# Attention: the values product moved between the two score units of a key block, the query-major units moved last, and a new order of the queue's transfers

## The chip, the cores and the metric

The kernel runs on one core of one Trainium2 chip. A time is device microseconds (us) of one execution. The profile is of one execution, taken by the hardware profiler; PE is TensorE's matmuls, PEld its weight loads, DVE is VectorE, ACT is ScalarE, POOL is GpSimd and SP is SyncE, which only issues transfers here.

## The reference, cut to what matters

The program is a two-layer block on 4 x 1024 tokens of 256 features. The first layer has a selective scan and a routed expert part. The second has an attention of 16 heads of 16 features with a linear position bias (ALiBi), whose result is added to that of a capacity-limited expert part. The change lies in the attention alone:

```python
q, k, v = (qkv[:, :, 0], qkv[:, :, 1], qkv[:, :, 2])
scores = jnp.einsum('bqhd,bkhd->bhqk', q, k) / math.sqrt(head_dim)
bias = -jnp.abs(pos[None, :] - pos[:, None]).astype(jnp.float32)
scores = scores + slopes[None, :, None, None] * bias[None, None]
probs = jax.nn.softmax(scores, axis=-1)
out = jnp.einsum('bhqk,bkhd->bqhd', probs, v).reshape(B, L, D)
```

## The kernel before

The attention works on 32 pairs of heads (4 batches, 8 pairs each), one after the other. For each pair the scores are computed twice.

- **Query-major units** (`first`, L1310, matmuls at L1317 and L1323): scores with queries on the partitions, only to find each query's maximum. A pair has 16 such units (8 query blocks by two halves of 512 keys). VectorE reduces each unit to two columns of maxima (`maximum`, L1425, the reduction at L1428). Two units may be in flight: unit u waits for the reduction of unit u - 2 (`s1_read`).
- **Score units** (`second`, L1332, matmuls at L1340 and L1346): the same scores with keys on the partitions and the maximum already subtracted. A key block `kb` (8 in a pair) has two, `half` 0 and 1, each for both heads and 512 queries. ScalarE turns each head's part into exponentials (L1402), so a block has four exponentials: numbers 0 and 1 from half 0, numbers 2 and 3 from half 1. There are three PSUM banks for them, so a score unit waits until the exponential two before it has ended: half 1 of a block waits for exponential 0 of the same block, half 0 of the next block for exponential 2.
- **Values product** (`values`, L1350, matmul at L1359): the exponentials of one key block times the values, eight matmuls added up in bank 6 over the pair's eight blocks. It waits for all four exponentials of its block. At block 0 of a pair it also waits for `o_read`: VectorE must have copied the result of the pair before out of bank 6 (L1466).

In a score unit the half that holds the diagonal (half 0 for blocks 0 to 3, half 1 for blocks 4 to 7) has up to four more matmuls (two ranges, and L1346). It is called long here, the other one short.

TensorE works ahead: in blocks 0 to 3 of pair p it does the query-major units 8 to 15 of pair p + 1, two for each block, and in blocks 4 to 7 the units 0 to 7 of pair p + 2 (`ahead`, L1180). `scores` (L1363) and the loop at L1380 set the order in a block: half 0, two query-major units, half 1, values product of the block before.

VectorE's order is written out at L1458: for pair p the reductions of blocks 1 to 7, then two additions of routed expert rows (`add_expert_rows`, L1414), then the two reductions that belong to block 0 of pair p + 1, and after them the copy of pair p's result (L1466). After block 3 it also negates the finished maxima and transposes them (L1430 to L1440, `turned`).

SyncE issues all transfers in one order (L1193 to L1247). `load(p)` is 13 transfers with the stacked queries, keys and bias rows of one pair, into a ring of four buffers. `maxima(p)` is 8 small transfers that write the transposed maxima into the query stack, after `turned`; half 0 of the pair's block 0 waits for them (`max_loaded`). `store(p)` is 8 transfers of the pair's result, after the copy (`o_read`). Before, a turn of the loop is: maxima of pair p + 1; wait until all values products of pair p are done; load of pair p + 4; store of pair p. The first four loads are issued ahead of the loop, with the maxima of pair 0 after the second.

Of the kernel before, what the change touches and what calls it, by code (L numbers as in the profile page):

```python
# [1120 lines left out]
QT = SEQ // P  # L1121
PAIRS = BATCH * HEADS // 2
RING = 4
# [9 lines left out]
def attention(nc, signals, X, v, q_dram, k_dram, bias_dram, o_dram, s_dram, route, y_dram, w, const):  # L1133
# [3 lines left out]
    with phase(nc, signals) as stack:  # L1137
# [42 lines left out]
        def ahead(kb, more):  # L1180

            at = [(1, u) for u in range(LEAD, UNITS)] + [(2, u) for u in range(LEAD)]
            return [(d, u) for d, u in at[2 * kb:2 * kb + 2] if d <= more]
# [9 lines left out]
        @block.sync  # L1193
        def _(sp):
            sp.dma_start(tri_q[:].rearrange("p a q -> p (a q)"), w["tri_by_query"]).then_inc(tables_loaded, 16)
            for s in range(RING):
                for h in range(2):
                    sp.dma_start(qs[s][head_rows(h, PART_ROWS, BIAS_ROWS), :], bias_dram[SLOPES * K_ROWS:, :]).then_inc(tables_loaded, 16)

            def load(p, s):  # L1200
                both_sides = lambda ap: ap.rearrange("o d t -> (o d) t").unsqueeze(1).to_broadcast([HD, 2, SEQ])
                for h in range(2):
                    bh = bass.ds(p * 2 + h, 1)
                    sp.dma_start(qs[s][head_rows(h, 0, 2 * HD), :], q_dram[0, bh].to_broadcast([2, HD, SEQ])).then_inc(stack_loaded[s], 16)
                    sp.dma_start(qs[s][head_rows(h, 2 * HD, HD), :], q_dram[1, bh].rearrange("o d t -> (o d) t")).then_inc(stack_loaded[s], 16)
                    for n, part_no in enumerate((0, 1, 0)):
                        sp.dma_start(ks[s][head_rows(h, n * HD, HD), :, :], both_sides(k_dram[part_no, bh])).then_inc(stack_loaded[s], 16)
                    sp.dma_start(ks[s][head_rows(h, PART_ROWS, BIAS_ROWS + MAX_ROWS), :, :],
                                 bias_dram[bass.ds(slope_of(p) * K_ROWS, K_ROWS), :].rearrange("(r a) t -> r a t", a=2)).then_inc(stack_loaded[s], 16)
                sp.dma_start(tri_k[s][:].rearrange("p a q -> p (a q)"),  # L1210
                             w["tri_by_key"][bass.ds(slope_of(p), 1)].rearrange("o p q -> (o p) q")).then_inc(stack_loaded[s], 16)

            def maxima(p, s):
                sp.wait_ge(turned, p + 1)
                for h in range(2):
                    for i in range(4):
                        at = 32 * i + 2 * QT * h
                        dst = qs[s][head_rows(h, FIRST_ROWS, MAX_ROWS), :].rearrange("n (b c) -> n b c", c=P)[:, :, 32 * i:32 * i + 32]
                        sp.dma_start(dst, negT[at:at + 2 * QT, :]).then_inc(max_loaded[s % 2], 16)

            def store(p, s):
                sp.wait_ge(o_read, p + 2)
                for h in range(2):
                    for half in range(2):
                        at = 32 * (2 * half + h)
                        cols = slice(half * 512, (half + 1) * 512)
                        sp.dma_start(o_dram[bass.ds(p * 2 * HD + h * HD, HD), cols], osb[s % 2][at:at + HD, :]).then_inc(o_stored[s % 2], 16)
                        sp.dma_start(s_dram[bass.ds(p * 2 + h, 1), cols], osb[s % 2][at + HD:at + HD + 1, :]).then_inc(o_stored[s % 2], 16)

            for s in range(2):  # L1230
                sp.sem_inc(o_stored[s], STORES)
            for p in range(RING):
                load(p, p)
                if p == 1:
                    maxima(0, 0)

            def body(p, s, turn, more=2):
                if more:
                    maxima(p + 1, (s + 1) % RING)
                if not isinstance(p, int):  # L1240
                    sp.wait_ge(pv_done, p * QT + QT + 2)
                    load(p + RING, s)
                store(p, s)

            over_pairs(sp, body)
            for s in range(2):
                sp.wait_ge(o_stored[s], STORES * (1 + PAIRS // 2))  # L1247
# [57 lines left out]
        def _(pe):  # L1305
# [4 lines left out]
            def first(p, s, u):  # L1310

                qb, half = u // 2, u % 2
                pe.wait_ge(s1_read, reusable(p * UNITS + u))
                for n, (side, a, b) in enumerate(first_ranges(qb, half)):
                    for h in range(2):
                        tile = head_rows(h, 0, FIRST_ROWS)
                        last = T.matmul(ps[:, 2 * half + h, a - half * 512:b - half * 512], qs[s][tile, qb * P:(qb + 1) * P].bitcast(F22),  # L1317
                                        ks[s][tile, side, a:b].bitcast(F22), start=n == 0, stop=True, skip_group_check=True)
                if half == qb // 4:
                    for part_no in range(2):  # L1320
                        for h in range(2):
                            tile = head_rows(h, 0, ROW_TILE)
                            last = T.matmul(ps[:, 2 * half + h, qb % 4 * P:qb % 4 * P + P], tri_q[tile, part_no, :],  # L1323
                                            tri_k[s][tile, part_no, :], start=False, stop=True, skip_group_check=True)
                last.then_inc(s1_done, 1)
# [6 lines left out]
            def second(p, s, kb, half):  # L1332

                u = (kb * 2 + half) * 2
                banks = [SCORE_BANKS[(u + h) % 3] for h in range(2)]
                pe.wait_ge(exp_ready, score_free(p, u + 1))
                for n, (side, a, b) in enumerate(second_ranges(kb, half)):
                    for h in range(2):
                        tile = head_rows(h)
                        last = T.matmul(ps[:, banks[h], a - half * 512:b - half * 512], ks[s][tile, side, kb * P:(kb + 1) * P].bitcast(F22),  # L1340
                                        qs[s][tile, a:b].bitcast(F22), start=n == 0, stop=True, skip_group_check=True)
                if half == kb // 4:
                    for part_no in range(2):
                        for h in range(2):
                            tile = head_rows(h, 0, ROW_TILE)
                            last = T.matmul(ps[:, banks[h], kb % 4 * P:kb % 4 * P + P], tri_k[s][tile, part_no, :],  # L1346
                                            tri_q[tile, part_no, :], start=False, stop=True, skip_group_check=True)
                last.then_inc(s2_done, 1)

            def values(p, s, kb):  # L1350
                n = p * QT + kb
                pe.wait_ge(exp_ready, n * 4 + 4 + EXP_BASE)
                if kb == 0:
                    pe.wait_ge(v_ready, p + 1)
                    pe.wait_ge(o_read, p + 1)
                for half in range(2):
                    for h in range(2):
                        c = 2 * half + h
                        last = T.matmul(ps[32 * c:32 * c + 32, 6, :], vs[s % 2][:, h, kb, :], prob[kb % 2][:, c, :],  # L1359
                                        start=(kb == 0), stop=(kb == QT - 1))  # L1360
                last.then_inc(pv_done, 1)

            def scores(p, s, kb, more):  # L1363

                if kb == 0:
                    pe.wait_ge(max_loaded[s % 2], (p // 2) * MAX_LOADS + MAX_LOADS)
                second(p, s, kb, 0)
                for d, u in ahead(kb, more):
                    if u == 0:
                        pe.wait_ge(stack_loaded[(p + d) % RING], ((p + d) // RING + 1) * STACK_LOADS)  # L1370
                    first(p + d, (p + d) % RING, u)
                second(p, s, kb, 1)

            pe.wait_ge(stack_loaded[0], STACK_LOADS)
            for u in range(UNITS):
                first(0, 0, u)
# [2 lines left out]
                first(1, 1, u)  # L1379
            for p in range(PAIRS):  # L1380
                s, more = p % RING, PAIRS - 1 - p
                for kb in range(QT):
                    scores(p, s, kb, more)
                    if kb > 0:
                        values(p, s, kb - 1)
                    elif p > 0:
                        values(p - 1, (p - 1) % RING, QT - 1)
            values(PAIRS - 1, (PAIRS - 1) % RING, QT - 1)

        @block.scalar  # L1390
# [563 lines left out]
```

## Time and profile before

| | us |
|---|---|
| median of 3 runs | 2018.49 (2015.96 to 2020.32) |
| the profiled execution's own time | 2020.4 |
| its span, first to last instruction | 2018.6 |
| start of the attention's first exponential (L1402) and of its last copy (L1466) | 1196.4 and 1944.3 |

The attention takes some 748 of the 2018.6 us (1944.3 - 1196.4). In a timeline a line is: start in us from the span's start, duration in us, engine, line of the kernel, operation, operands with their shapes, number of instructions merged into the line, and in brackets the idle time of the engine before it with what ended it. A matmul's recorded end includes its way through the array, so the distance between starts says more than durations do.

### The profile page before, as it was taken

The numbers are of one execution on the slowest core, as the hardware profiler recorded it, in microseconds if no ns is written. First come the engines' busy times: TensorE is split into PE (matmuls) and PEld (weight loads), VectorE is DVE, ScalarE is ACT, GpSimd is POOL, SyncE is SP. The second block draws the span as 40 slices with busy tenths as digits, with TensorE's granted clock in tenths as the row PEclk, the third lists the DMA queues.
The fourth block names the chain that finished last, engine by engine and source line by source line (L and its number), as shares of the span: only waits on it lengthen the run. The fifth ranks groups of instructions, "written<-read, shape, count | busy, mean of one in ns | idle before, by whom it ended". The sixth has DMA issues, their size and how long they took to land. (4 is left out here: it accounts for less than half of the span.)

```text
span 2018.6 us, 36657 instructions
## 1 busy us (share of the span) xinstructions
PE 1698.7 (84%) x11472; PEld 1043.8 (52%) x11473; DVE 1163.8 (58%) x1727; ACT 854.9 (42%) x1616; POOL 318.7 (16%) x512
## 2 busy tenths in 40 slices
PE   4449899999997998838699568999999999999946
PEld 4326466666664787723489434444444444444415
DVE  4641222222222577473455277988998988989813
ACT  2212122222222331313344116777777777777730
POOL 0041121121121443000332101111111111111100
PEclk9999899999999999868799859999999999999978
DMA  4152011111112121207544433444344434444126
GB/s 152 39 192 72 29 46 43 47 46 42 46 46 68 56 62 42 76 16 273 202 156 130 92 62 66 82 75 73 71 80 83 80 75 71 74 84 84 24 64 207
DMA packets 108934, 168.01 MB, mean 83 GB/s; under 512 B 22852, under 2 KB 69956, under 8 KB 108460
## 3 DMA queue, kind: packets, MB, share of 16 engines
q1 hardware_dynamic: 98284, 137.87, 26.4%
q0 software_dynamic: 10560, 28.85, 6.2%
q8 instruction: 67, 1.10, 0.2%
q14 instruction: 23, 0.19, 0.0%
HBM read 119.59 MB, written 46.55 MB: 82 GB/s over the span
## 5 line engine op out<-in xcount | busy, mean ns | idle before, releaser
L1402 ACT ACTIVATE prob<-ps_attn 128x512 f32<-128x512 f32 x1024 | 555.9, 595 | 258.9 <-PE ps_attn L1346 189.2
L1428 DVE TENSOR_REDUCE top<-ps_attn 128x2 f32<-128x1024 f32 x512 | 602.2, 1219 | 95.9 <-PE ps_attn L1323 64.7
L1340 PE MATMUL ps_attn<-q_stack,k_stack 54*128 54x512 f32 (+3 forms) x1408 | 260.8, 411 | 39.8 <-ACT prob L1402 14.4
L1340 PEld LDWEIGHTS ps_attn<-q_stack,k_stack 54*128 54x128 f32 x1408 | 118.6, 185 | 312.9 <-ACT prob L1402 273.2
L1359 PE MATMUL ps_attn<-prob,v_stage 128*32 128x512 f32 x2048 | 274.2, 608 | 0.2 <-ACT prob L1402 0.2
L1317 PE MATMUL ps_attn<-k_stack,q_stack 52*128 52x512 f32 (+3 forms) x1408 | 215.1, 382 | 42.7 <-DMA tri_by_key<-in_tri_by_key 33.3
L999 DVE TENSOR_TENSOR hidden<-silu,ps_routed 128x512 f32<-128x512 f32 x72 | 49.5, 688 | 214.8 <-PE ps_routed L927 214.8
L1317 PEld LDWEIGHTS ps_attn<-k_stack,q_stack 52*128 52x128 f32 x1408 | 129.8, 194 | 64.8 <-DMA tri_by_key<-in_tri_by_key 33.8
L927 PE MATMUL ps_routed<-wg,rows_t 128*128 x288 | 137.5, 600 | 1.1 <-ACT rows_t L966 0.6
L936 PE MATMUL ps_routed<-wd,hidden_t 128*128 x576 | 136.2, 379 | 1.0 <-DVE hidden_t L1004 1.0
L927 PE MATMUL ps_routed<-wu,rows_t 128*128 x288 | 136.5, 596 | 0.0
L936 PEld LDWEIGHTS ps_routed<-wd,hidden_t 128*128 128x128 f32 x576 | 109.4, 190 | 46.3 <-issue 35.2
L1258 POOL COPY v_stage<-v 128x128 f32 (+1 forms) x64 | 16.8, 289 | 637.8 <-PE ps_attn L1359 637.2
L1004 DVE COPY hidden_t<-ps_routed 128x512 f32<-128x512 f32 x72 | 49.8, 692 | 116.2 <-PE ps_routed L918 116.2
L976 ACT COPY y_rows<-ps_routed 128x256 f32<-128x256 f32 x72 | 26.8, 373 | 208.0 <-PE ps_routed L936 208.0
L971 ACT ACTIVATE silu<-ps_routed 128x512 f32<-128x512 f32 x72 | 43.0, 597 | 120.3 <-PE ps_routed L927 120.3
L927 PEld LDWEIGHTS ps_routed<-wu,rows_t 128*128 128x128 f32 x288 | 55.3, 192 | 70.0 <-issue 70.0
L895 POOL DMA_INDIRECT rows<-xn_rows_dram,row_tokens x72 | 70.1, 974 | 58.3 <-POOL row_tokens L892 58.3
L1323 PE MATMUL ps_attn<-tri_by_key,tri_by_query 64*128 64x128 bf16 x1024 | 76.6, 228 | 0.0
L288 PE MATMUL ps_route<-ident,xn_stage 128*128 128x128 f32 x128 | 35.0, 376 | 47.7 <-DVE xn_stage L392 47.3
L1346 PE MATMUL ps_attn<-tri_by_query,tri_by_key 64*128 64x128 bf16 x1024 | 74.6, 223 | 0.0
L927 PEld LDWEIGHTS ps_routed<-wg,rows_t 128*128 128x128 f32 x288 | 49.6, 192 | 36.7 <-issue 36.7
(220 smaller groups left out, 2493.5 us busy)
## 6 DMA issues: line engine op xcount, KB each, us to landing
k_stack<-k_dram SPq DMA_DIRECT2D x192, 128.0 KB
y_rows_dram<-y_rows SPq DMA_DIRECT2D x72, 128.0 KB, 1.7
xn_rows_dram<-xn_stage SPq DMA_DIRECT2D x64, 128.0 KB, 1.7
wi_raw<-in_wi SPq DMA_DIRECT2D x8, 1024.0 KB, 5.3
wo_raw<-in_wo SPq DMA_DIRECT2D x8, 1024.0 KB, 7.7
q_dram<-qk_part SPq DMA_DIRECT2D x16, 512.0 KB, 4.1
k_dram<-qk_part SPq DMA_DIRECT2D x16, 512.0 KB, 4.8
q_stack<-q_dram SPq DMA_DIRECT2D x64, 128.0 KB
```

The lines of the kernel that those rows point to most:

```text
L895: nc.gpsimd.indirect_dma_start(xg[s][:], None, xn_dram, bass.IndirectOffsetOnAxis(ap=ids[s][:, 0:1], axis=0)).then_inc(gathered[s], 16)
L927: last = nc.tensor.matmul(ps[:, bank, :], xt[s][:, k, :], wt[:, bass.ds(e, 1), k, :], start=(k == 0), stop=(k == HC - 1))
L936: last = nc.tensor.matmul(ps_y, ht[s][:, c, :], wd[:, bass.ds(e, 1), c, :], start=(c == 0), stop=(c == IC - 1))
L999: nc.vector.tensor_tensor(h[s][:], sg[s][:], ps[:, 2 + s, :], ALU.mult).then_inc(h_ready, 1)
L1004: nc.vector.tensor_copy(ht[s][:], ps_ht[s]).then_inc(ht_ready, 1)
L1317: last = T.matmul(ps[:, 2 * half + h, a - half * 512:b - half * 512], qs[s][tile, qb * P:(qb + 1) * P].bitcast(F22), ks[s][tile, side, a:b ...
L1323: last = T.matmul(ps[:, 2 * half + h, qb % 4 * P:qb % 4 * P + P], tri_q[tile, part_no, :], tri_k[s][tile, part_no, :], start=False, stop=T ...
L1340: last = T.matmul(ps[:, banks[h], a - half * 512:b - half * 512], ks[s][tile, side, kb * P:(kb + 1) * P].bitcast(F22), qs[s][tile, a:b].bi ...
L1346: last = T.matmul(ps[:, banks[h], kb % 4 * P:kb % 4 * P + P], tri_k[s][tile, part_no, :], tri_q[tile, part_no, :], start=False, stop=True, ...
L1359: last = T.matmul(ps[32 * c:32 * c + 32, 6, :], vs[s % 2][:, h, kb, :], prob[kb % 2][:, c, :], start=(kb == 0), stop=(kb == QT - 1))
L1402: nc.scalar.activation(prob[kb % 2][:, c, :], ps[:, SCORE_BANKS[u % 3], :], ACT.Exp, scale=UNIT[c % 2]).then_inc(exp_ready, 1)
L1428: V.reduce_max(top[:, half, :, qb], ps[:, 2 * half:2 * half + 2, :], AX.X).then_inc(s1_read, 1)
```

## The change

TensorE's order in a key block becomes: half 0, values product of the block before, half 1, two query-major units. The wait for the transferred maxima moves ahead of the loop over blocks. SyncE loads three pairs ahead of the loop and in turn p issues: maxima of pair p + 1; load of pair p + 3, which waits only until the values products of pair p - 1 are done; store of pair p. The order on VectorE, ScalarE and GpSimd stays as it was.

```diff
-            for p in range(RING):
+            for p in range(RING - 1):
                 load(p, p)
                 if p == 1:
                     maxima(0, 0)
...
                 if more:
                     maxima(p + 1, (s + 1) % RING)
-                if not isinstance(p, int):
-                    sp.wait_ge(pv_done, p * QT + QT + 2)
-                    load(p + RING, s)
+                if not isinstance(p, int) or p + RING - 1 < PAIRS:
+                    sp.wait_ge(pv_done, p * QT + 2)
+                    load(p + RING - 1, (s + RING - 1) % RING)
                 store(p, s)
...
-            def scores(p, s, kb, more):
-
-                if kb == 0:
-                    pe.wait_ge(max_loaded[s % 2], (p // 2) * MAX_LOADS + MAX_LOADS)
-                second(p, s, kb, 0)
-                for d, u in ahead(kb, more):
-                    if u == 0:
-                        pe.wait_ge(stack_loaded[(p + d) % RING], ((p + d) // RING + 1) * STACK_LOADS)
-                    first(p + d, (p + d) % RING, u)
-                second(p, s, kb, 1)
-
...
             for p in range(PAIRS):
                 s, more = p % RING, PAIRS - 1 - p
+                pe.wait_ge(max_loaded[s % 2], (p // 2) * MAX_LOADS + MAX_LOADS)
                 for kb in range(QT):
-                    scores(p, s, kb, more)
+                    second(p, s, kb, 0)
                     if kb > 0:
                         values(p, s, kb - 1)
                     elif p > 0:
                         values(p - 1, (p - 1) % RING, QT - 1)
+                    second(p, s, kb, 1)
+                    for d, u in ahead(kb, more):
+                        if u == 0:
+                            pe.wait_ge(stack_loaded[(p + d) % RING], ((p + d) // RING + 1) * STACK_LOADS)
+                        first(p + d, (p + d) % RING, u)
             values(PAIRS - 1, (PAIRS - 1) % RING, QT - 1)
```

## Rows read from the trace of the kernel before

**Rows 1.** The page's groups, the reduction of the query-major units.
```profile
L1428 DVE TENSOR_REDUCE top<-ps_attn 128x2 f32<-128x1024 f32 x512 | 602.2, 1219 | 95.9 <-PE ps_attn L1323 64.7
```

**Rows 2.** The copy's line, 1250 to 1860 us: durations in ns, first and last start.
```profile
L1466 DVE COPY o_stage<-ps_attn x27: 678/680/682, 1254.7 to 1856.3; 128x512 f32<-128x512 f32 x27
```

**Rows 3.** Timeline of PE, blocks 6 and 7 of a pair, 0 and 1 of the next.
```profile
1408.85 0.50 PE L1340 MATMUL ps_attn<-q_stack,k_stack 54*128 54x256 f32 x4
...
1409.41 1.07 PE L1359 MATMUL ps_attn<-prob,v_stage 128*32 128x512 f32 x8
1410.40 0.50 PE L1340 MATMUL ps_attn<-q_stack,k_stack 54*128 54x512 f32 x2
1410.74 0.40 PE L1317 MATMUL ps_attn<-k_stack,q_stack 52*128 52x512 f32 x2
...
1411.68 0.55 PE L1340 MATMUL ps_attn<-q_stack,k_stack 54*128 54x128 f32 x4
...
1413.76 0.50 PE L1340 MATMUL ps_attn<-q_stack,k_stack 54*128 54x512 f32 x2 [0.41 <-DMA q_stack<-neg_top_t]
...
1415.59 1.07 PE L1359 MATMUL ps_attn<-prob,v_stage 128*32 128x512 f32 x8
1416.59 0.50 PE L1340 MATMUL ps_attn<-q_stack,k_stack 54*128 54x384 f32 x4
...
1417.03 0.72 PE L1317 MATMUL ps_attn<-k_stack,q_stack 52*128 52x512 f32 x6
...
1417.99 0.51 PE L1340 MATMUL ps_attn<-q_stack,k_stack 54*128 54x512 f32 x2
1418.42 1.06 PE L1359 MATMUL ps_attn<-prob,v_stage 128*32 128x512 f32 x8
```

**Rows 4.** Timeline of ACT, the same blocks 6 and 7.
```profile
1409.52 1.08 ACT L1402 ACTIVATE prob<-ps_attn 128x512 f32<-128x512 f32 x2 [0.24 <-PE ps_attn L1346]
1411.03 1.09 ACT L1402 ACTIVATE prob<-ps_attn 128x512 f32<-128x512 f32 x2 [0.42 <-PE ps_attn L1340]
1412.40 1.08 ACT L1402 ACTIVATE prob<-ps_attn 128x512 f32<-128x512 f32 x2 [0.29 <-PE ps_attn L1346]
```

**Rows 5.** Timeline of ACT from 1418.45 us, exponentials 2 and 3 of block 1.
```profile
1418.54 1.09 ACT L1402 ACTIVATE prob<-ps_attn 128x512 f32<-128x512 f32 x2
```

**Rows 6.** Timeline of DVE, from block 3 of a pair to block 0 of the next.
```profile
1400.05 2.36 DVE L1428 TENSOR_REDUCE top<-ps_attn 128x2 f32<-128x1024 f32 x2 [0.51 <-PE ps_attn L1317]
...
1403.14 0.21 DVE L1440 STREAM_TRANSPOSE neg_top_t<-neg_top 128x32 f32<-128x32 f32 x1
...
1411.32 2.36 DVE L1428 TENSOR_REDUCE top<-ps_attn 128x2 f32<-128x1024 f32 x2 [0.47 <-PE ps_attn L1323]
...
1414.71 2.36 DVE L1428 TENSOR_REDUCE top<-ps_attn 128x2 f32<-128x1024 f32 x2
1416.99 0.68 DVE L1466 COPY o_stage<-ps_attn 128x512 f32<-128x512 f32 x1
```

**Rows 7.** Timeline of SP's issues, 1401 to 1418 us.
```profile
1405.06 5.30 SPq L1219 DMA_DIRECT2D q_stack<-neg_top_t  x8
1416.90 0.69 SPq L1204 DMA_DIRECT2D q_stack<-q_dram  x1
```

**Rows 8.** Stretches of 2 us: busy time by engine, PE's granted clock, DMA share, GB/s.
```profile
1434.00:1436.00 2.00, 1.88 (x22) 0.84 (x22) 1.53 (x3) 1.41 (x3) 0.00 (x0) 1.00 0.03 4
```

**Rows 9.** Timeline of PE in the first pair, from block 4's query-major units.
```profile
1214.44 0.90 PE L1317 MATMUL ps_attn<-k_stack,q_stack 52*128 52x128 f32 x4 [4.42 <-DMA tri_by_key<-in_tri_by_key]
...
1221.91 0.50 PE L1340 MATMUL ps_attn<-q_stack,k_stack 54*128 54x512 f32 x2
```

**Rows 10.** The stretch behind that idle time, columns as in rows 8.
```profile
1214.00:1216.00 2.00, 1.56 (x12) 1.18 (x12) 0.37 (x1) 0.00 (x0) 0.00 (x0) 0.50 0.12 49
```

**Rows 11.** Timeline of PE in the output projection, behind a shorter idle time.
```profile
1996.42 1.77 PE L1549 MATMUL ps_out<-w_out,o_t 128*128 128x256 f32 x7 [2.14 <-DVE o_t L1528]
```

**Rows 12.** The stretch behind that one, columns as in rows 8.
```profile
1997.00:2000.00 3.00, 3.00 (x15) 2.42 (x13) 0.62 (x2) 0.00 (x0) 0.00 (x0) 1.00 0.66 235
```

## The prediction

> **What bounds the kernel now.** Only the attention changes, so I read that stretch alone: first the page's groups, then the copy's line for the length of a pair, then the engines' timelines side by side over a pair's end. The page shows VectorE's largest group, 602.2 us of reductions with 95.9 us of idle time before them, which end when TensorE delivers [rows 1]: VectorE isn't the bound, though it has little room. The copies, one in each pair, give the pair: 27 of them from 1254.7 to 1856.3 us, so 601.6 / 26 = 23.14 us [rows 2].
>
> TensorE looks busy throughout, but its starts follow a loop with ScalarE. In block 7 half 0 starts at 1410.40 [rows 3], exponential 0 at 1411.03 (0.63 later) and half 1 at 1411.68 (0.65 after the exponential's start) [rows 3, 4]. In block 6 the values product follows a long half 1 after 0.56 (1408.85 to 1409.41) and occupies 0.99 (to 1410.40); another one takes 1.00 (1415.59 to 1416.59) [rows 3]. The sum, 0.63 + 0.65 + 0.56 + 0.99 = 2.83, is the distance of the two halves 1 (1408.85 to 1411.68) [rows 3]. The loop is thus half 0, exponential 0, half 1, values product. The query-major units lie in the shadow of exponential 0 and cost nothing. Eight blocks are 22.6 us; the rest of the pair is mostly half 0 of block 0, which waits for the maxima, PE idle 0.41 [rows 3].
>
> **The change, part by part.** *The loop.* The values product now fills the time of exponential 0, the units that of exponential 2. The new loop is half 1, exponential 2, next half 0, values product. A short half 1 reaches exponential 2 after 0.55 (1417.99 to 1418.54) [rows 3, 5], a long one after 0.67 (1408.85 to 1409.52), in block 7 0.72 (1411.68 to 1412.40) [rows 3, 4]. From exponential to half I keep 0.65. From half 0 to the values product I take 0.56 for a long half and 0.43 for a short one (1417.99 to 1418.42) [rows 3]. One wait is new: the values product now comes before half 1 and needs exponential 3. That ends 1.08 after exponential 2 starts [rows 4]; a short half 0 gets there at 0.65 + 0.43 = 1.08 too, so only the handover is left. I take 0.05 in blocks 4 to 7 (ends 0 and 0.10). From half 1 to half 1:
> - blocks 0 to 1, 1 to 2, 2 to 3: 0.55 + 0.65 + 0.56 + 1.00 = 2.76 each;
> - 3 to 4: 0.55 + 0.65 + 0.48 + 1.00 = 2.68;
> - 4 to 5, 5 to 6, 6 to 7: 0.67 + 0.65 + 0.48 + 1.00 = 2.80 each;
> - 7 to 0: 0.72 + 0.65 + 0.56 + 1.00 = 2.93.
>
> That is 22.29 us, 0.85 less than now, if nothing else waits. The units have to fit between a half and the next: 1.20 (0.55 + 0.65), of which 0.34 pass before their matmuls start (1410.40 to 1410.74) [rows 3]. The 0.86 left hold their first part, 0.72 [rows 3], with the diagonal's matmuls behind it; I take 0, with 0.1 per block as the other end.
>
> *The copy.* This is the term that decides. The values product of block 0 adds into the bank that the copy of the pair before empties, and VectorE makes that copy only after the two reductions of block 0. Their units used to run before half 1 of block 0; now they run after it, while the values product of block 0 moves ahead of half 1 of block 1. Both moves eat the slack. Count from half 1 of block 7:
> - TensorE reaches the values product of block 0 at 2.93 + 0.55 + 0.65 + 0.56 = 4.69.
> - Block 7's units start 0.44 after a long half (1416.59 to 1417.03) [rows 3], and their reduction 0.58 later (1410.74 to 1411.32) [rows 3, 6]: 1.02. From there VectorE runs to the copy's end as now: two reductions, two additions, two reductions, copy, from 1411.32 to 1416.99 + 0.68 = 1417.67, 6.35 us in which it waits for no other engine [rows 6]. So the copy ends at 7.37, and with the handover the values product starts at 7.42.
>
> TensorE stands still for 7.42 - 4.69 = 2.73 us in each pair, in program order: half 1 of block 1 and its units are queued behind the values product, ScalarE runs dry behind that, and VectorE too. A pair becomes 22.29 + 2.73 = 25.02, 1.88 more than 23.14. This holds for the boundaries from pair 0 to 1 up to 29 to 30, which are 30 (ahead of pair 31 there are no units left): +56 us; the last boundary saves 0.85.
>
> The reductions are the larger part of that 6.35. Two of them take 2.36 with 1.219 each [rows 1, 6], so the second starts 1.14 after the first. [...]
>
> *The queue.* The maxima start at 1405.06 although the transposition ended at 1403.35 [rows 6, 7]: load and store stood ahead of them. The new order removes those 1.7 us, but the units of block 3 now come after its half 1. Counted from half 1 of block 3: units at 0.34, reduction at 0.92, transposed 3.30 later (1400.05 to 1403.35) [rows 6] at 4.22. The maxima arrived 8.7 after their first issue (1405.06 to the wait's end, 1413.76) [rows 3, 7], so at 12.9, and half 0 of block 0 is reached at 2.68 + 3 x 2.80 + 1.37 = 12.45. A wait of up to 0.5 may stay. It costs nothing: VectorE would start block 0's reductions at 1.02 + 3.39 = 4.41 (1411.32 to 1414.71) [rows 6] and TensorE has delivered at 2.93 + 0.34 + 0.58 = 3.85, so 0.56 is hidden by VectorE. GpSimd's staging and gathers wait for earlier products than before and are not late.
>
> *The first pair.* There TensorE waits 4.42 us for the load of pair 2, behind which the load of pair 3 was queued, and its clock falls to 0.50, the 1.2 GHz level [rows 9, 10]. From block 4's units to half 0 of block 6 it takes 7.47 (1214.44 to 1221.91) [rows 9] where two blocks less 0.34 are 5.32: another 2.15. Now the load of pair 3 is issued after block 3, and TensorE needs the load of pair 2 only behind half 1 of block 4. I take -6 us (ends 0 and -6.6).
>
> **Sum:** +56 - 1 - 6 = +49. The profiled execution (2020.4 us, of which the span is 2018.6) would come to 2069; it stands 1.9 above the median 2018.49, which becomes 2068.
>
> **The rivals.** *A, the clock falls in each pair.* TensorE would stand some 2.6 us. An idle time of 2.14 left the clock at 1.00 [rows 11, 12], one of 4.42 brought it to 0.50 [rows 9, 10]; 2.6 is nearer to the first. If it falls, each pair pays up to the 2.15 above: 30 x 2.15 = 65, about 2133. [...]
>
> *B, the load is late.* It starts behind the maxima, at 4.22 + 5.30 [rows 7] and some 0.5 for the steps between, 10.0 after half 1 of block 3. Now its first issue is at 1416.90 [rows 7], and by 1434 the transfers have faded to a share of 0.03 [rows 8]: 17.1 us, so it is there at 27.1. It is needed in block 4 of the next pair, at 25.02 + 2.68 + 0.44 = 28.1. The margin is 1.0; each us beyond it costs a us per pair, so 1 to 2 late is 30 to 60 more, 2098 to 2128.
>
> *C, faster.* If the copy were in time, the shorter loop would stand: 31 x -0.85 and -6, so 1986. This decides where VectorE's path to the copy is 2.73 shorter than 6.35, at 3.62; the rows show no idle time in it to give up [rows 6].
>
> *D, no difference.* The order of the units is as described but the stall is near 0.85, which the shorter loop pays. That would need a copy 1.88 earlier; the rows give no place for it.
>
> **How the numbers follow.** The forecast gets 0.70, A 0.10, B 0.14, C 0.04, D 0.02. The forecast's own range: down 10 us if exponential 3 costs no wait (4 x 0.05 x 30 = 6) and the handovers are shorter; up 25 if the units don't quite fit (0.1 x 8 x 30 = 24) or a short half 1 needs 0.63 to its exponential as half 0 does (0.08 x 8 x 30 = 19), or the first pair gains nothing: 2058 to 2093. To hold 8 in 10 I widen it to 2054 to 2110, which takes in mild forms of A and B. A measurement of this kernel tells about 0.2% from no change; slower by more than that gets 0.94, within 0.02, faster 0.04.
>
> **What would show it.** In the changed profile: the values product of block 0 of each pair with PE idle for 2 to 3 us before it, ended by VectorE's copy L1466; copies 25.0 us apart; blocks otherwise 2.7 to 2.8 apart; no idle time above 0.6 for the maxima; no wait of several us in the first pair; granted clock 1.00 through the attention. I would be wrong if the copies lie 23 us apart or less, if the longest wait is for a load, or if the clock falls once in each pair.

## The result, and the profile after

The changed kernel takes 2111.21 us (median; 2106.67 to 2112.87) where the kernel before takes 2018.84 beside it: 92 us more, a ratio of 1.0459 (95% interval 1.0439 to 1.0478). The forecast was 2068, its range ended at 2110. The profiled execution's span is 2107.9 us, with a mean granted clock of 0.92 where it was 0.94.

The page shows first where the time is. These are two of its groups (columns as in [rows 1], which the first line answers to) and its line of TensorE's granted clock in 40 slices:

```profile
PEclk9989999999998998778998699999999999999988
...
L1423 DVE TENSOR_REDUCE top<-ps_attn 128x2 f32<-128x1024 f32 x512 | 602.8, 1220 | 185.5 <-PE ps_attn L1317 121.4
...
L1359 PE MATMUL ps_attn<-prob,v_stage 128*32 128x512 f32 x2048 | 289.1, 637 | 69.3 <-DVE o_stage L1461 68.1
```

The values product, which had next to no idle time before it, now has 69.3 us, and 68.1 of them end with VectorE's copy (L1461, formerly L1466). The reductions are as long as before, but VectorE's idle time before them went from 95.9 to 185.5: it is waiting for the TensorE that waits for it. The line of clocks, whose attention slices are nearly all 9s, says nothing of what follows; it averages over 53 us a slice.

The copy's line (1250 to 1900 us, first and last start) gives the pair, and the timeline of DVE five copies one by one:

```profile
L1461 DVE COPY o_stage<-ps_attn x25: 679/681/685, 1250.8 to 1884.0; 128x512 f32<-128x512 f32 x25
```

```profile
1407.30 0.68 DVE L1461 COPY o_stage<-ps_attn 128x512 f32<-128x512 f32 x1
...
1435.01 0.68 DVE L1461 COPY o_stage<-ps_attn 128x512 f32<-128x512 f32 x1
...
1461.51 0.68 DVE L1461 COPY o_stage<-ps_attn 128x512 f32<-128x512 f32 x1
...
1487.99 0.68 DVE L1461 COPY o_stage<-ps_attn 128x512 f32<-128x512 f32 x1
...
1513.23 0.68 DVE L1461 COPY o_stage<-ps_attn 128x512 f32<-128x512 f32 x1
```

The mean is (1884.0 - 1250.8) / 24 = 26.38 us in place of 23.14 [rows 2], but there are three kinds of pairs: 27.71, 26.50, 26.48 and 25.24 us stand here in a row. The work is the same in all of them. The timeline of PE over the end of the first of them answers to [rows 3]:

```profile
1400.53 0.55 PE L1340 MATMUL ps_attn<-q_stack,k_stack 54*128 54x128 f32 x4
...
1402.48 0.50 PE L1340 MATMUL ps_attn<-q_stack,k_stack 54*128 54x512 f32 x2 [0.57 <-ACT prob L1397]
...
1404.04 0.50 PE L1340 MATMUL ps_attn<-q_stack,k_stack 54*128 54x512 f32 x2
...
1405.23 0.50 PE L1340 MATMUL ps_attn<-q_stack,k_stack 54*128 54x384 f32 x4
...
1408.13 1.24 PE L1359 MATMUL ps_attn<-prob,v_stage 128*32 128x512 f32 x8 [2.27 <-DVE o_stage L1461]
1409.30 0.80 PE L1340 MATMUL ps_attn<-q_stack,k_stack 54*128 54x512 f32 x2
...
1411.89 1.94 PE L1359 MATMUL ps_attn<-prob,v_stage 128*32 128x512 f32 x8
```

Half 1 of block 7 starts at 1400.53, the values product of block 0 at 1408.13, 7.60 us later, with PE idle for 2.27 us until the copy. That is the stall. Behind it the next values product takes 1.94 us where it takes 1.07 elsewhere, and the halves 0.80 where they take 0.50. The same place three pairs on:

```profile
1488.82 1.07 PE L1359 MATMUL ps_attn<-prob,v_stage 128*32 128x512 f32 x8 [2.27 <-DVE o_stage L1461]
...
1491.56 1.07 PE L1359 MATMUL ps_attn<-prob,v_stage 128*32 128x512 f32 x8
```

The idle time is the same 2.27 and the products are fast. The stretches behind the two stalls, and behind the two between and after them (columns as in [rows 8]), tell why:

```profile
1409.00:1412.00 3.00, 3.00 (x28) 2.13 (x28) 1.44 (x2) 1.09 (x2) 0.00 (x0) 0.50 0.48 120
1436.00:1439.00 3.00, 3.00 (x20) 1.31 (x14) 0.33 (x1) 0.76 (x2) 0.45 (x1) 0.53 0.61 141
1463.00:1466.00 3.00, 3.00 (x28) 2.11 (x28) 1.53 (x2) 1.10 (x3) 0.00 (x0) 0.58 0.56 133
1489.00:1492.00 3.00, 2.91 (x32) 1.36 (x28) 1.41 (x2) 1.33 (x3) 0.43 (x1) 1.00 0.62 137
1515.00:1518.00 3.00, 3.00 (x28) 2.09 (x28) 1.40 (x2) 1.09 (x2) 0.00 (x0) 0.50 0.62 137
```

The granted clock (the column after POOL's) is 0.50 to 0.58 behind the stalls with slow products, at or near the 1.2 GHz level, and 1.00 behind the one with fast ones. Of the 29 distances between the copies of the first 30 pairs, 22 are 26.4 us or more and 7 lie at 25.24 to 25.26. They come in a turn: 27.7, 26.5, 26.5 and 25.24 us, or the last three of these without the first. A turn has thus four pairs or three, so it doesn't follow the ring of four buffers; what sets it, no run here tests.

VectorE's timeline answers to [rows 6]:

```profile
1401.67 2.36 DVE L1423 TENSOR_REDUCE top<-ps_attn 128x2 f32<-128x1024 f32 x2 [0.50 <-PE ps_attn L1323]
...
1405.04 2.35 DVE L1423 TENSOR_REDUCE top<-ps_attn 128x2 f32<-128x1024 f32 x2
1407.30 0.68 DVE L1461 COPY o_stage<-ps_attn 128x512 f32<-128x512 f32 x1
1410.57 2.36 DVE L1423 TENSOR_REDUCE top<-ps_attn 128x2 f32<-128x1024 f32 x2 [2.58 <-PE ps_attn L1317]
```

From block 7's reduction to the copy's end it works for 6.31 us (1401.67 to 1407.98) without a wait for another engine, and then stands 2.58 us.

The loss is thus made of two parts. The undisturbed pair is longer by 25.24 - 23.14 = 2.10, which times 30 is 63 us. The mean pair is longer than the undisturbed one by 26.38 - 25.24 = 1.14, which times 30 is 34 us. The first pair, below, gave back 8, and 63 + 34 - 8 = 89 us is what the two profiled spans differ by (2107.9 - 2018.6).

### The profile page after: what moved, and what is told of

It is laid out like the page before. It is cut to its first block and busy times, and to the rows that moved or that the text cites. A ratio compares the mean times of both kernels' runs of the same rounds, so it can differ in the third digit from the quotient of the medians.

```text
span 2107.9 us, 36650 instructions
## 1 busy us (share of the span) xinstructions
PE 1733.9 (82%) x11472; PEld 1064.5 (50%) x11473; DVE 1167.0 (55%) x1727; ACT 855.0 (41%) x1616; POOL 326.0 (15%) x512
## 5 line engine op out<-in xcount | busy, mean ns | idle before, releaser
L1423 DVE TENSOR_REDUCE top<-ps_attn 128x2 f32<-128x1024 f32 x512 | 602.8, 1220 | 185.5 <-PE ps_attn L1317 121.4
L1397 ACT ACTIVATE prob<-ps_attn 128x512 f32<-128x512 f32 x1024 | 555.8, 595 | 350.9 <-PE ps_attn L1346 198.9
L1359 PE MATMUL ps_attn<-prob,v_stage 128*32 128x512 f32 x2048 | 289.1, 637 | 69.3 <-DVE o_stage L1461 68.1
L1340 PE MATMUL ps_attn<-q_stack,k_stack 54*128 54x512 f32 (+3 forms) x1408 | 274.0, 431 | 33.1 <-ACT prob L1397 26.1
L1340 PEld LDWEIGHTS ps_attn<-q_stack,k_stack 54*128 54x128 f32 x1408 | 126.9, 199 | 313.0 <-ACT prob L1397 254.8
L1317 PE MATMUL ps_attn<-k_stack,q_stack 52*128 52x512 f32 (+3 forms) x1408 | 223.6, 399 | 35.5 <-DMA tri_by_key<-in_tri_by_key 28.6
L1317 PEld LDWEIGHTS ps_attn<-k_stack,q_stack 52*128 52x128 f32 x1408 | 141.2, 210 | 60.0 <-DMA tri_by_key<-in_tri_by_key 28.8
L1258 POOL COPY v_stage<-v 128x128 f32 (+1 forms) x64 | 22.6, 380 | 715.9 <-PE ps_attn L1359 715.1
L1359 PEld LDWEIGHTS ps_attn<-prob,v_stage 128*32 128x32 f32 x2048 | 41.9, 110 | 124.1 <-issue 75.8
```

What stands on the lines that cost most here:

```text
L1397: nc.scalar.activation(prob[kb % 2][:, c, :], ps[:, SCORE_BANKS[u % 3], :], ACT.Exp, scale=UNIT[c % 2]).then_inc(exp_ready, 1)
L1423: V.reduce_max(top[:, half, :, qb], ps[:, 2 * half:2 * half + 2, :], AX.X).then_inc(s1_read, 1)
```

## The experiments

The theory: the values product of block 0 waits for VectorE's copy (63 us), and the standing TensorE loses its clock in most pairs (34 us). Rivals: the queue's new order makes the pairs long, by late transfers; or the order within a block is itself slower. All ratios are to the kernel before, run beside each variant. The pair's length is always from the copy's line, as above.

**The stall taken away: copy first.** In VectorE's loop of the changed kernel the copy goes ahead of the additions and the reductions of block 0; the values product it needs is done by then.

```diff
+                dve.wait_ge(pv_done, p * QT + QT + 2)
+                dve.wait_ge(o_stored[s % 2], (p // 2) * STORES + STORES)
+                V.tensor_copy(osb[s % 2][:], ps[:, 6, :]).then_inc(o_read, 1)
                 add_expert_rows(p, s % 2)
                 if more:
                     maxima(p + 1, (s + 1) % RING, 0, 2 if more == 2 and not isinstance(p, int) else more - 1)
-                dve.wait_ge(pv_done, p * QT + QT + 2)
-                dve.wait_ge(o_stored[s % 2], (p // 2) * STORES + STORES)
-                V.tensor_copy(osb[s % 2][:], ps[:, 6, :]).then_inc(o_read, 1)
```

> Theory (the values product of block 0 waits for VectorE's copy, and behind that idle time TensorE's clock falls in three pairs of four): with the copy made before the two additions and the two reductions, nothing is left to wait for. No idle time above 0.6 us before the values product, granted clock 1.00, a pair falls from 26.3 us to 23.5 where VectorE's lag is the next limit, or to 23.8 to 23.9 where the load is (first issue to landing 17 us): 2030 to 2040. Rival (the queue's new order makes the pairs long): the pairs stay above 25, 2080 or more. Rival (the new order within a block is slow by itself): blocks stay, but they already measure 2.75 to 2.86, so a pair would be 24 or more, 2050.

Measured: 2032.94 us, ratio 1.0063 (1.0040 to 1.0086). The copy's line, and one wait from the timeline of PE:

```profile
L1458 DVE COPY o_stage<-ps_attn x27: 690/692/692, 1271.8 to 1888.6; 128x512 f32<-128x512 f32 x27
```

```profile
1418.30 0.50 PE L1317 MATMUL ps_attn<-k_stack,q_stack 52*128 52x256 f32 x4 [0.63 <-DVE top L1423]
```

A pair takes (1888.6 - 1271.8) / 26 = 23.72 us. TensorE no longer waits for the copy but, in block 1, 0.63 us for a reduction: VectorE now does copy and additions ahead of block 0's units and is late for the next ones. Moving three lines of VectorE's program brings back 78 of the 92 us. Both rivals fall: queue and order within a block are those of the changed kernel.

**Half the stall: copy between the two reductions of block 0.**

```diff
-            def maxima(p, s, kb, more):
-                for d, u in ahead(kb, more):
+            def maxima(p, s, kb, more, between=None):
+                for n, (d, u) in enumerate(ahead(kb, more)):
+                    if n == 1 and between:
+                        between()
                     maximum(p + d, u)
...
+                def copy():
+                    dve.wait_ge(pv_done, p * QT + QT + 2)
+                    dve.wait_ge(o_stored[s % 2], (p // 2) * STORES + STORES)
+                    V.tensor_copy(osb[s % 2][:], ps[:, 6, :]).then_inc(o_read, 1)
...
+                    maxima(p + 1, (s + 1) % RING, 0, left, copy)
```

> The copy between the two reductions: it ends 1.14 us sooner, so TensorE's idle time before the values product falls from 2.27 to about 1.1. Theory: the clock falls only behind the longer idle time, so it stays at 1.00 here, and a pair takes 25.24 - 1.14 = 24.1: about 2043. If any such wait takes the clock down, the pairs differ among each other as they do now and their mean is about 25.3: 2080.

Measured: 2042.59 us, ratio 1.0109 (1.0085 to 1.0133), a pair of (1876.7 - 1249.6) / 26 = 24.12. The copy's line, the wait and the stretch behind it:

```profile
L1463 DVE COPY o_stage<-ps_attn x27: 676/681/682, 1249.6 to 1876.7; 128x512 f32<-128x512 f32 x27
```

```profile
1395.15 1.07 PE L1359 MATMUL ps_attn<-prob,v_stage 128*32 128x512 f32 x8 [1.14 <-DVE o_stage L1463]
```

```profile
1395.00:1398.00 3.00, 2.76 (x32) 1.49 (x36) 2.21 (x2) 1.30 (x3) 1.60 (x2) 1.00 0.63 163
```

The idle time fell by one reduction, 2.27 to 1.14, as did the pair, 25.24 to 24.12. The clock stays at 1.00 in this stretch, and the copies lie 24.1 us apart throughout. Half the idle time therefore costs less than half of what the whole one does: it has no fall of the clock in it.

**The parts alone: the queue's order, TensorE's order.** The first kernel has the diff's changes of `load` and its wait and no other, the second has TensorE's part and no other.

> The queue's new order with TensorE's old one. Theory: no stall for the copy (block 0's units are early again), clock 1.00, no wait for the maxima (0.41 per pair less). The load, though, now starts behind the maxima: by the trace of before transposed at 1403.35, first issue 5.6 later, landed 17.1 later at 1426.1, needed at 1402.3 plus a pair; a pair can't be under 23.9. First pair 8 us less: 2018.8 - 8 + 0.75 x 30 = 2033. If the load is in time: 22.7 per pair, 1999. Rival (the queue makes the pairs long): 2080 or more.

> TensorE's new order with the queue's old one. Theory: the whole loss is TensorE's order; stall and falling clock stay, pairs of 25.2 to 27.7 as now, and the first pair waits for its load again (8 us): about 2119. Rival (the queue): near 2019 to 2040.

Measured: the queue alone 2015.71 us, ratio 0.9978 (0.9963 to 0.9994), pair (1900.0 - 1249.5) / 28 = 23.23; TensorE's order alone 2117.12 us, ratio 1.0478 (1.0453 to 1.0503), pair (1892.1 - 1259.2) / 24 = 26.37. The copy's line of each, and a wait from each timeline of PE:

```profile
L1466 DVE COPY o_stage<-ps_attn x29: 678/680/682, 1249.5 to 1900.0; 128x512 f32<-128x512 f32 x29
```

```profile
1444.71 0.56 PE L1317 MATMUL ps_attn<-k_stack,q_stack 52*128 52x128 f32 x4 [0.43 <-DMA tri_by_key<-in_tri_by_key]
```

```profile
L1461 DVE COPY o_stage<-ps_attn x25: 676/678/681, 1259.2 to 1892.1; 128x512 f32<-128x512 f32 x25
```

```profile
1215.88 0.90 PE L1317 MATMUL ps_attn<-k_stack,q_stack 52*128 52x128 f32 x4 [4.12 <-DMA tri_by_key<-in_tri_by_key]
```

And from the waits of the queue alone, 1250 to 1850 us: who waited for what, us in total, times, the longest.

```profile
PE ps_attn L1317 <- DMA tri_by_key<-in_tri_by_key: 5.3, 12, 0.9
```

The loss is TensorE's order, all of it, against a VectorE that keeps its own. With the old queue the first pair waits again for its load (4.12 us); the changed kernel does not wait there. Its median is 6 us lower, though the intervals of the two ratios overlap. The queue alone I had expected at 2033: the load does come late, but TensorE stands for it in only 12 of some 26 pairs, 5.3 us in all, and 0.43 us in the pair shown. I had taken a pair of 22.7 without the wait for the maxima as what the load must beat, and it is 23.05 at the least; and I had taken 17.1 us to landing for every load.

**The stall kept, TensorE given work in it.** In the changed kernel half 1 of block 1 is computed three more times, uncounted, ahead of the waiting values product. The added products go into the same banks, which the counted ones then write anew, so they are work without use.

```diff
-            def second(p, s, kb, half):
+            def second(p, s, kb, half, counted=True):
...
-                last.then_inc(s2_done, 1)
+                if counted:
+                    last.then_inc(s2_done, 1)
...
                     second(p, s, kb, 0)
+                    if kb == 1 and p > 0:
+                        for _ in range(3):
+                            second(p, s, 1, 1, False)
                     if kb > 0:
                         values(p, s, kb - 1)
```

> The changed kernel, with half 1 of block 1 computed three more times (uncounted) ahead of the values product of block 0: TensorE has work while it would wait for the copy, the wait itself stays. Theory (idle time takes the clock down): granted clock 1.00, every pair takes the 25.24 us that the undisturbed pairs of the changed kernel take, the mean falls from 26.4 to 25.2: about 2076. Rival (the pairs of 26.5 and 27.7 come from transfers that arrive late): their pattern stays, 2105 or more.

Measured: 2090.88 us, ratio 1.0354 (1.0327 to 1.0381). The copies are 25.24 to 25.26 us apart in most pairs and 26.4 to 26.5 in 8; the mean is (1892.5 - 1252.5) / 25 = 25.60. The timeline of PE in one of the slow pairs, and the stretch behind it:

```profile
1404.55 0.96 PE L1340 MATMUL ps_attn<-q_stack,k_stack 54*128 54x512 f32 x6 [0.77 <-ACT prob L1401]
1406.05 1.77 PE L1360 MATMUL ps_attn<-prob,v_stage 128*32 128x512 f32 x8 [0.54 <-DVE o_stage L1465]
```

```profile
1406.00:1408.00 2.00, 1.95 (x10) 0.43 (x12) 0.00 (x0) 0.00 (x0) 0.66 (x1) 0.57 0.61 149
```

The added work had to wait 0.77 us for exponential 0 and then ended 0.54 us before the copy. So two idle times of 1.31 us together were left, and with them 8 falls of the clock in place of 22.

**The stall filled better.** The same, with half 0 of block 1 also computed twice more ahead of the counted one.

```diff
+                    if kb == 1 and p > 0:
+                        for _ in range(2):
+                            second(p, s, 1, 0, False)
                     second(p, s, kb, 0)
```

> As the filled stall, with half 0 of block 1 also computed twice more, uncounted, ahead of the counted one: of the two idle times that were left in each pair (0.77 for exponential 0 and 0.54 for the copy) the second goes. Theory (the less TensorE stands, the less often its clock falls): no pair of 26.5 left, all at 25.24 to 25.3, granted clock 1.00: 2091 less some 8 x 1.27, so 2080; the stall alone then costs 2080 - 2020 = 60. If falls have to do with something else than standing still, 6 to 9 of them stay: 2090.

Measured: 2086.54 us, ratio 1.0342 (1.0322 to 1.0362). The copy's line, the filled stall in the timeline of PE, and a stretch over it:

```profile
L1468 DVE COPY o_stage<-ps_attn x25: 676/680/682, 1271.9 to 1884.0; 128x512 f32<-128x512 f32 x25
```

```profile
1399.58 0.98 PE L1340 MATMUL ps_attn<-q_stack,k_stack 54*128 54x512 f32 x6 [0.77 <-ACT prob L1404]
1400.48 1.06 PE L1360 MATMUL ps_attn<-prob,v_stage 128*32 128x512 f32 x8
```

```profile
1400.00:1405.00 5.00, 4.91 (x50) 2.26 (x46) 2.44 (x3) 2.41 (x6) 0.84 (x1) 1.00 0.55 121
```

No fall is left behind a boundary: the pairs take 25.5 us each ((1884.0 - 1271.9) / 24 = 25.50). That is 0.26 more than the undisturbed pair, because the filling is now longer than the wait (no idle time stands before the values product), and that 8 us over 30 pairs explains why 2080 was missed by 6. Useless work on TensorE makes the changed kernel 25 us faster: the granted clock is what it buys. One fall stands elsewhere, in the last pair, which has no query-major units. There TensorE is idle for 1.27, 0.69 and 0.69 us, with matmuls between, ahead of 1980.94, 1983.69 and 1985.85 us, and the stretch behind is:

```profile
1986.00:1989.00 3.00, 3.00 (x14) 0.68 (x14) 0.00 (x0) 0.29 (x1) 0.00 (x0) 0.52 0.07 17
```

**VectorE's order once more, and the pair's boundary.** Four variants sought a version faster than both. The first is the changed kernel with VectorE's order copy, two reductions, two additions. The other three have a lead of ten query-major units in place of eight and the wait for the next pair's maxima moved from half 0 of block 0 to the units of block 7: with TensorE's old order and the new queue; with the old order and the old queue, its load one block earlier (`p * QT + QT + 1`); and on top of the first variant.

```diff
-LEAD = 8
+LEAD = 10
...
+                if kb == QT - 1 and more:
+                    pe.wait_ge(max_loaded[(s + 1) % 2], ((p + 1) // 2) * MAX_LOADS + MAX_LOADS)
                 for d, u in ahead(kb, more):
```

> The changed kernel with VectorE's order copy, two reductions of block 0, two additions. Theory: as with the copy first there is no stall, and block 1's units no longer find VectorE 0.8 us behind, only some 0.3: 23.72 falls to 23.1 to 23.3, so 2012 to 2020. If the load is the limit (17.1 us to landing): 23.8, no faster than the copy first, 2033.

> TensorE's old order in a block, the new queue, a lead of ten units in place of eight, and the wait for the next pair's maxima moved from half 0 of block 0 to the units of block 7. With the queue alone the maxima had landed 2 us before they were needed and TensorE still stood 0.3 us there; if that is the price of a second wait in front of a unit that nothing hides, the pair falls by 0.3 to 22.8 to 23.0: 2004 to 2010. If the 0.3 belongs to the pair's boundary whatever is waited for: 2016 as with the queue alone. If the load is late by a block's fraction as there, 0.1 to 0.3 per pair stay on top.

> The kernel before, with the same lead and the same moved wait, and its load of four pairs ahead issued after the values product of block 6 in place of block 7, behind which no score unit of the pair is left. Loads are never late. If the second wait costs 0.3 and maxima land in time (transposed 2.8 us earlier, the queue free 3.5 us earlier): pairs of 22.75, 2020 - 12 = 2008, with the first pair's wait for its load kept. If the 0.3 belongs to the boundary: 2020.

> TensorE's new order with VectorE's order copy, two reductions, two additions, a lead of ten units and the wait for the next pair's maxima in front of block 7's units. The boundary of 3.33 falls to the 2.93 that its steps add up to, and the pair from 23.25 to 22.85: 2018 - 12 = 2006. If VectorE's lag only moves to other blocks: 23.2, 2018.

Measured: 2018.13 us, ratio 0.9983 (0.9968 to 0.9997); 2013.51, 0.9972 (0.9956 to 0.9988); 2017.61, 0.9986 (0.9972 to 0.9999); 2014.39, 0.9982 (0.9968 to 0.9996). The copy's line of the four in this order, and of the first the wait of TensorE for VectorE's reductions, 1250 to 1850 us:

```profile
L1458 DVE COPY o_stage<-ps_attn x28: 691/692/692, 1267.8 to 1896.2; 128x512 f32<-128x512 f32 x28
```

```profile
L1467 DVE COPY o_stage<-ps_attn x28: 680/682/685, 1267.5 to 1887.0; 128x512 f32<-128x512 f32 x28
```

```profile
L1467 DVE COPY o_stage<-ps_attn x29: 678/682/684, 1252.6 to 1896.0; 128x512 f32<-128x512 f32 x29
```

```profile
L1460 DVE COPY o_stage<-ps_attn x28: 691/692/692, 1268.5 to 1892.8; 128x512 f32<-128x512 f32 x28
```

```profile
PE ps_attn L1317 <- DVE top L1423: 9.1, 26, 0.5
```

The pairs take 23.27, 22.94, 22.98 and 23.12 us (by the same division). With VectorE's order mended, TensorE's new order is thus about as fast as the old one, not faster: what its shorter loop saves goes to VectorE's lag, of which some 0.35 us per pair stay (9.1 / 26), and to the boundary. Moving the wait for the maxima gave less than the 0.3 to 0.4 us I expected: 0.15 in the new order (23.27 to 23.12), 0.16 with the old queue (23.14 to 22.98), and with the old order and the new queue some 0.1, since 0.2 of the 0.29 between 23.23 and 22.94 is the load's lateness, which is gone there. What holds half 0 of block 0 back for the rest stays open (see the queue, below). The fastest kernel measured is the second, old order in a block, new queue and moved wait, 0.28% faster than the kernel before, with an interval that overlaps those of the other three variants here and of the queue alone.

## Why the prediction was right or wrong

**The direction and the mechanism were right.** The values product of block 0 waits for the copy, in every pair, PE idle 2.27 us. Counted from half 1 of block 7 it starts at 7.60 where the sum said 7.42: the reduction begins at 1.14 and not 1.02, VectorE's path is 6.31 and not 6.35, and from the copy's end to the product it takes 0.15 (1407.98 to 1408.13), not 0.05.

**The pair's sum was 0.2 short.** An undisturbed pair takes 25.24 us, the sum said 25.02. With its 30 boundaries that is 7 us of the 43 that are missing. That it was no shorter is luck in one place: half 0 of block 0 starts 1.95 after half 1 of block 7 (1400.53 to 1402.48), where the sum's terms give 0.72 + 0.65 = 1.37, but the stall ends with the copy, whenever TensorE gets there, and hides the difference.

**The step that failed is the clock.** The sum took it at 1.00 throughout, so a fall stood in it at nothing, and rival A, which has the fall, got 0.10, on the ground that an idle time of 2.14 had left the clock at 1.00 [rows 11, 12] and one of 4.42 had not [rows 9, 10], and that what was to come was nearer to the first. It came to 2.27, only 0.13 more, and the clock fell behind 22 of 30 stalls. The row with 2.14 was one occurrence; the runs show that at such lengths the clock falls in some cases and not in others, with the same code and the same idle time. From one case that went well nothing could be said about thirty. Rival A as I wrote it, a fall in each pair and 65 us, overshoots: the clock falls in three pairs of four. The price I named, up to 2.15 us for a fall, has the right size: pairs with one are 1.2 to 2.5 us longer than undisturbed ones, 1.14 in the mean over all pairs, 34 us. With it the forecast would have been 2102, and with the 0.2 of the pair's sum 2109.

**The first pair** was right in kind and size: its first copy comes at 1223.0 us in place of 1231.3 before, 8 us sooner, where I took 6; with the old queue it comes at 1232.6.

**The queue** was right in that the wait for the maxima costs nothing in the changed kernel, and the load is in time at a pair of 25 us or more (rival B). It was wrong in taking the 0.41 us before half 0 of block 0 [rows 3] for a wait for the maxima alone. Before, the profile puts this idle time down to the maxima in 11 of 28 pairs (1238 to 1870 us, 4.5 us in all) and to ScalarE in 17 (4.6 us in all). With the new queue the maxima are there early, no wait is put down to them any more, and the boundary stands at 0.57 all the same. The row at 1402.48 puts the 0.57 down to an exponential (L1397), but the one that half 0 needs is the first of these two of block 7:

```profile
1401.25 1.09 ACT L1397 ACTIVATE prob<-ps_attn 128x512 f32<-128x512 f32 x2 [0.50 <-PE ps_attn L1346]
```

One takes 0.6 us, so it had ended some 0.6 us before half 0 started.

**The shorter loop** was right for blocks 1 to 7: in the pair from 1489.81 to 1506.45 us the halves 1 start 2.68 to 2.81 us apart. But it was worth less than the 0.85 us per pair that rival C gave it: the variants without a stall came to 23.1 to 23.7, not 22.29. VectorE's lag and the boundary's 0.57, which the stall had hidden, took its place.

## What to carry to other kernels

When an engine's order is changed, follow the results through every other engine's written-out order: here the product was moved ahead of work that VectorE does before the copy the product waits for, and three lines on VectorE were worth 78 us. A stall on TensorE of a few us is not only its own length; look at the granted clock behind it stretch by stretch, count in how many of its occurrences it falls, and don't take one occurrence in the old trace for a limit. Pairs of equal work that take three different times are the sign to look for.

## What the runs showed of the hardware

The fall of the clock depends on how long TensorE stands, but not on that alone. Over some 30 equal boundaries each: idle 2.27 us, clock down behind 22; two idle times of 0.77 and 0.54 with 1 us of matmuls between, 8; a single one of 1.14, none; a single one of 0.77 with the rest filled, none. No length in this list is a safe limit: in the last pair of that last kernel the clock fell behind idle times of 1.27, 0.69 and 0.69 us. And at a pair's boundary TensorE starts 0.3 to 0.6 us late (0.57 in the changed kernel) though the exponential it needs had ended; moving one of its two waits away shortened the pair by 0.1 to 0.16 us, and the rest has no cause that these runs show.
